# Five tables selected for all tiles and seven for tiles 2 and 3, with 70 gathers, in a recommendation tower

### What does this kernel compute?

```python
e = jnp.stack([tbl_0[ids[:, 0]], ..., tbl_25[ids[:, 25]]], axis=1)
combined = jnp.concatenate([dense[:, None, :], e], axis=1)
interactions = jnp.einsum('bfd,bgd->bfg', combined, combined)
iu, ju = jnp.triu_indices(27, k=1)
z = jnp.concatenate([dense, interactions[:, iu, ju]], axis=1)
h = jnp.concatenate([z, dense], axis=1)
h = jnp.maximum(h @ W_top1 + b_top1, 0.0)     # 607 x 512
h = jnp.maximum(h @ W_top2 + b_top2, 0.0)     # 512 x 256
y = h @ W_top3
```

### What does the change do?

Two tables leave the early kind, and three join the late kind (one of them was gathered for every tile), so that there are twelve hot tables: five early and seven late. The gathers become 21, 21, 14 and 14, 70 in all; in tile 3 the fourteen tables make an even count, and the gather of one table for all samples goes. The first Gram product is put into the selection of the sixth table. The late ids are spread for tiles 2 and 3 alone, the dense rows of the first weights are loaded one table later and into the place of the second layer's weights, the clearing of the Gram bank and a cast move on VectorE, a late selection waits for its comparisons one by one, and there are 40 products to keep TensorE busy in place of 48.

```diff
-HOT_FROM = [0, 0, 0, 0, 0, 0, 0, 2, 2, 2, 2]
+HOT_FROM = [0, 0, 0, 0, 0, 2, 2, 2, 2, 2, 2, 2]
-SPREAD = [2, 4, 7, HOT]
+SPREAD = [2, 4, EARLY, 7, HOT]
-GROUPS.append([range(a, b) for a, b in ((0, 4), (4, DUOS), (DUOS, DUOS + 1), (DUOS + 1, DUOS + 5), (DUOS + 5, 2 * DUOS),
-                                        (2 * DUOS, 2 * DUOS + 1))])
-LAST_HALF_GROUPS = 3, 6
+GROUPS.append([range(a, b) for a, b in ((0, 4), (4, DUOS), (DUOS, DUOS + 4), (DUOS + 4, 2 * DUOS - 1), (2 * DUOS - 1, 2 * DUOS))])
+LAST_HALF_GROUPS = 2, 5
-KEEP_WARM = 48
+KEEP_WARM = 40
...
# VectorE, ahead of the first comparison
             nc.vector.memset(ones16[:, :], 1.0)
+            nc.vector.memset(p_gram[:, :], 0.0).then_inc(s_clear, 1)
             dve.wait_ge(s_ids_first, 16)
             nc.vector.tensor_copy(ids16_first[:, :], ids_first[:, :]).then_inc(s_ids16_first, 1)
-            dve.wait_ge(s_ids_rows, 16)
-            nc.vector.tensor_copy(ids16[:, :], ids_rows[:, :]).then_inc(s_ids16, 1)
...
             nc.vector.tensor_copy(idb[0:HP, 0, :], p_tr[0][0:HP, :]).then_inc(s_idb_first, 1)
+            dve.wait_ge(s_ids_rows, 16)
+            nc.vector.tensor_copy(ids16[:, :], ids_rows[:, :]).then_inc(s_ids16, 1)
...
# TensorE, behind the early selections and groups of tile 0
+            select(5, 0, 4)
+            gram(0, 0)
+            select(5, 4, HR)
+            gram(0, 1)
+            select(5, HR, HR + 2)
+            turn_group(1, 0)
+            gram(0, 2)
+            select(5, HR + 2, HR + 5)
+            gram(0, 3)
+            select(5, HR + 5)
+            turn_group(1, 1)
+            select(6, 0, HR)
+            layer1_dense(0)
+            select(6, HR)
+            turn_all_pairs(0)
+            turn_group(1, 2)
+            layer1_first(0)
             select(7, 0, HR)
-            for part in range(GRAM_PARTS):
-                gram(0, part)
-                select(7, HR + 2 * part, HR + 2 * part + 2)
...
+            turn_group(1, 3)
+            turn_group(1, 4)
+            turn_group(1, 5)
+            select(9, 0, 6)
+            gram(1, 0)
...
             turn_group(2, 2)
             turn_group(2, 3)
-            layer1_others(1)
+            layer2(1, 0)
             gram(2, 0)
-            layer2(1, 0)
             layer2(1, 1)
             gram(2, 1)
             turn_group(3, 0)
...
             keep_warm(p_hot, KEEP_WARM, 64)
             turn_all_pairs(2)
-            turn_group(3, 2)
             layer1_first(2)
             gram(3, 0)
             layer1_others(2)
             gram(3, 1)
+            turn_group(3, 2)
             layer2(2, 0)
             layer2(2, 1)
             turn_group(3, 3)
             turn_group(3, 4)
-            turn_group(3, 5)
             layer2(2, 2)
             layer2(2, 3)
```

More of the change, by code:

```diff
@@ L47 @@
 DUOS = (NT - LAST) // 2
-assert LAST + 2 * DUOS + 1 == NT
-GROUPS.append([range(a, b) for a, b in ((0, 4), (4, DUOS), (DUOS, DUOS + 1), (DUOS + 1, DUOS + 5), (DUOS + 5, 2 * DUOS),
-                                        (2 * DUOS, 2 * DUOS + 1))])
-LAST_HALF_GROUPS = 3, 6
+assert LAST + 2 * DUOS == NT
+GROUPS.append([range(a, b) for a, b in ((0, 4), (4, DUOS), (DUOS, DUOS + 4), (DUOS + 4, 2 * DUOS - 1), (2 * DUOS - 1, 2 * DUOS))])
+LAST_HALF_GROUPS = 2, 5
 SHIFTS = (F - 1) // 2
@@ L67 @@
 PIECES_READ = [1, 3, 4]
-KEEP_WARM = 48
-AFTER_HOT = [[], [("group", 0, 0)], [("group", 0, 1)], [("dense",)], [("group", 0, 2)], [("group", 0, 3), ("group", 0, 4)], []]
+KEEP_WARM = 40
+AFTER_HOT = [[], [("group", 0, 0)], [("group", 0, 1)], [("dense",), ("group", 0, 2)], [("group", 0, 3), ("group", 0, 4), ("group", 0, 5)]]
 ITEMS = []
@@ L75 @@
     ITEMS += [("hot", _i)] + AFTER_HOT[_i]
-ITEMS += [("group", 1, 0), ("group", 1, 1), ("group", 1, 2), ("hot", 7), ("group", 1, 3), ("group", 1, 4)]
-ITEMS += [("hot", 8), ("group", 2, 0), ("hot", 9), ("group", 2, 1), ("hot", 10)]
+ITEMS += [("group", 1, 0), ("hot", 5), ("group", 1, 1), ("hot", 6), ("group", 1, 2), ("hot", 7), ("hot", 8)]
+ITEMS += [("group", 1, 3), ("group", 1, 4), ("group", 1, 5), ("hot", 9), ("group", 2, 0), ("hot", 10), ("group", 2, 1), ("hot", 11)]
 ITEMS += [("group", 2, g) for g in range(2, len(GROUPS[2]))]
@@ L85 @@
     _turned += _item[0] != "hot"
-BY_VECTOR = [("group", 3, 1), ("group", 3, 3), ("group", 3, 5)]
+BY_VECTOR = [("group", 3, 1), ("group", 3, 3)]
 EYE, B1 = 0, P
@@ L121, in of_last @@
 def of_last(n):
-    half, duo = (0, n) if n < DUOS else (1, n - DUOS - 1)
-    return (None, LAST + 2 * DUOS) if n == DUOS else (half, LAST + 2 * duo)
+    half, duo = divmod(n, DUOS)
+    return half, LAST + 2 * duo
 def pair_rows():
@@ L160, in build @@
         idx = sb("idx", [P, T, NT], i32)
-        cell = sb("cell", [P, 2, 2 * DUOS + 1], i32)
-        row = sb("row", [P, 2 * DUOS + 1], i32)
+        cell = sb("cell", [P, 2, 2 * DUOS], i32)
+        row = sb("row", [P, 2 * DUOS], i32)
         dense_rows = sb("dense_rows", [P, T, D])
@@ L191, in build @@
         pairs = sb("pairs", [KP, PC, P])
-        w1s = sb("w1s", [P, 2 + PC, H1])
+        w1s = sb("w1s", [P, PC, H1])
         w1d = sb("w1d", [P, H1])
         w2s = sb("w2s", [P, N1, H2])
+        w1d_parts = w2s[:, :, :].rearrange("p k n -> p (k n)").rearrange("p (k n) -> p k n", n=H1)
         b2s = sb("b2s", [P, H2])
@@ L277, in spread_ids @@
                 a, b = SPREAD[n : n + 2]
-                rows_of = bass.AP(ids_half.tensor, ids_half.offset + (a - 2) * B, [[0, P], [B, b - a], [1, B]])
-                sp.dma_start(idb[:, a:b, :], rows_of).then_inc(s_idb[n], 16)
+                first = hot_columns(a).start
+                rows_of = bass.AP(ids_half.tensor, ids_half.offset + (a - 2) * B + first, [[0, P], [B, b - a], [1, B - first]])
+                sp.dma_start(idb[:, a:b, first:], rows_of).then_inc(s_idb[n], 16)
             sp.dma_start(idx[:, :, :], ids.rearrange("(t p) f -> p t f", p=P)).then_inc(s_ids, 16)
@@ L297, in _ @@
             for i in range(RAWS, HOT):
-                sp.wait_ge(s_tr, hot_done(i - RAWS))
+                if i - RAWS < EARLY:
+                    sp.wait_ge(s_tr, hot_done(i - RAWS))
+                else:
+                    sp.wait_ge(s_low, 2 * (i - RAWS + 1))
                 load_hot(i)
-                if i == RAWS:
-                    sp.dma_start(w1s[:, 0:2, :], w1[0 : 2 * D, :].rearrange("(k p) n -> p k n", p=D)).then_inc(s_w1d_in, 16)
+                if i == 3:
                     spread_ids(2)
[L303 to L306, removed]
+                elif i == 4:
+                    sp.dma_start(w1d_parts, w1[0 : 2 * D, :].rearrange("(k p) n -> p k n", p=D)).then_inc(s_w1d_in, 16)
+                elif i == 5:
+                    spread_ids(3)
+                    sp.dma_start(w1s[0:KP, 0, :], w1_pairs[:, 0, :]).then_inc(s_w1p, 16)
+                elif i == 6:
+                    for c in range(1, PC):
+                        sp.dma_start(w1s[0:KP, c, :], w1_pairs[:, c, :]).then_inc(s_w1p, 16)
+                elif i == 8:
+                    sp.wait_ge(s_w1d, 1)
                     sp.dma_start(w2s[:, :, :], w2_rows).then_inc(s_w2, 16)
@@ L345, in copy_out @@
                     half, f = of_last(GROUPS[t][g][0])
-                    if half is None:
-                        return copy(xt[:, t, :, 1 + f], bank[:, 0:P])
                     size = 2 * len(GROUPS[t][g])
@@ L413, in _ @@
             for i in range(EARLY):
-                if i == EARLY - 2:
+                if i == EARLY - 1:
                     upper(EARLY)
-                elif i == EARLY - 1:
-                    upper(EARLY + 1)
                 copy_here("hot", i)
@@ L420, in _ @@
                     copy_here(*item)
+            upper(6)
             act.wait_ge(s_small, 16)
             copy_here("group", 1, 0)
+            copy_here("hot", 5)
+            upper(7)
             copy_here("group", 1, 1)
+            pick(0, 0, PC)
+            copy_here("hot", 6)
+            upper(8)
+            pairs_out(0)
             copy_here("group", 1, 2)
+            relu(0, range(N1))
             copy_here("hot", 7)
             upper(9)
[L428 to L431, removed]
             copy_here("hot", 8)
             upper(10)
-            relu(0, range(N1))
+            copy_here("group", 1, 3)
+            copy_here("group", 1, 4)
+            copy_here("group", 1, 5)
+            copy_here("hot", 9)
+            upper(11)
             copy_here("group", 2, 0)
@@ L438, in _ @@
             pairs_out(1)
-            copy_here("hot", 9)
+            copy_here("hot", 10)
             copy_here("group", 2, 1)
-            copy_here("hot", 10)
+            relu(1, range(N1))
+            copy_here("hot", 11)
             copy_here("group", 2, 2)
             copy_here("group", 2, 3)
-            relu(1, range(N1))
             copy_here("group", 3, 0)
@@ L448, in _ @@
             pairs_out(2)
+            relu(2, range(N1))
             copy_here("group", 3, 2)
-            relu(2, range(N1))
             copy_here("group", 3, 4)
```

(68 more changed lines are left out.)

### What did one profiled run look like?

The page is one execution under the profiler, slowest core; times in us unless marked ns, Lnnn a source line. Parts: engine busy times, 40 slices in busy tenths (PEclk is TensorE's granted clock), DMA queues, the critical chain, the costliest instruction groups (busy, mean ns, idle before and its releaser), DMA issues.

```text
span 108.7 us, 3605 instructions
## 1 busy us (share of the span) xinstructions
PE 101.1 (93%) x1560; PEld 68.0 (63%) x1560; DVE 65.5 (60%) x193; ACT 36.9 (34%) x68; POOL 68.7 (63%) x72
## 2 busy tenths in 40 slices
PE   5999999899997999998999999997999999979990
PEld 1324445344443544547889888896997878958970
DVE  3299999979599999987609992260000360039122
ACT  0600041506063053844439833235452032411320
POOL 0768677777777777787777777776777776000000
PEclk9999999999999999999999999999999999999999
DMA  3879999999999779735417422212113212100000
GB/s 38 245 194 166 256 246 268 241 345 232 229 222 219 199 204 265 224 77 154 119 48 201 91 57 71 53 51 58 48 54 75 53 50 54 30 0 6 0 0 0
DMA packets 7494, 13.97 MB, mean 129 GB/s; under 512 B 2472, under 2 KB 3889, under 8 KB 7478
## 3 DMA queue, kind: packets, MB, share of 16 engines
q1 hardware_dynamic: 4720, 8.92, 32.4%
q0 software_dynamic: 2176, 4.46, 16.7%
q10 hardware_dynamic: 582, 0.36, 1.3%
HBM read 13.72 MB, written 0.01 MB: 126 GB/s over the span
## 4 chain that ended last, share of the span: by engine, by line
PE 71%; DMA 13%; DVE 7%; ACT 5%; issue 1%; ACTq 1%; SPq 0%; DVEq 0%
PE p_hot L672 19%; PE p_h L672 11%; PE p_gram L711 11%; PE p_h L748 10%; DMA raw<-table 9%; PE p_h L777 7%; PE p_tr L693 6%; DMA ids_rows<-hot_ids 3%; PE p_h L730 2%; PE p_pair L736 2%; DVE onehot L514 2%; ACT xt L355 2%; PE p_hot L783 2%; DVE rest L523 1%; PE p_hot L748 1%
## 5 line engine op out<-in xcount | busy, mean ns | idle before, releaser
L325 POOL DMA_INDIRECT rows<-table,idx x53 | 54.3, 1025 | 18.5 <-issue 15.5
L552 DVE STREAM_TRANSPOSE zs<-p_gram 128x864 f32<-128x864 f32 (+4 forms) x10 | 6.4, 688 | 21.2 <-PE p_gram L711 21.2
L333 POOL DMA_INDIRECT rows<-stack,row x15 | 14.2, 946 | 4.6 <-issue 4.6
L514 DVE TENSOR_SCALAR onehot<-idb,hot_row 125x512 bf16<-125x512 f16 x40 | 14.9, 373 | 0.0
L355 ACT COPY xt<-p_hot 128x512 f32<-128x512 f32 (+1 forms) x7 | 6.8, 969 | 20.6 <-PE p_hot L672 20.6
L711 PEld LDWEIGHTS p_gram<-xt 128*27 128x27 f32 x1024 | 10.7, 104 | 3.9 <-issue 2.3
L711 PE MATMUL p_gram<-xt 128*27 128x27 f32 x1024 | 12.6, 192 | 0.4 <-ACT xt L355 0.3
L748 PE MATMUL p_h<-pairs,w1s 117*128 117x128 f32 x84 | 11.7, 281 | 0.7 <-ACT pairs L455 0.4
L353 ACT COPY xt<-p_tr 128x512 f32<-128x512 f32 (+1 forms) x14 | 9.1, 671 | 6.5 <-PE p_tr L693 6.5
L672 PE MATMUL p_hot<-onehot,low 125*128 125x512 bf16 (+1 forms) x56 | 11.3, 342 | 0.0
L748 PEld LDWEIGHTS p_h<-pairs,w1s 117*128 117x128 f32 x84 | 10.2, 191 | 1.3 <-ACT pairs L455 0.6
(11 more groups left out here) (66 smaller groups left out, 117.4 us busy)
## 6 DMA issues: line engine op xcount, KB each, us to landing
raw<-table SPq DMA_DIRECT2D x10, 448.0 KB
rows<-table,idx POOLq DMA_INDIRECT x53, 5.5
w1s<-w SPq DMA_DIRECT2D x3, 234.0 KB
raw<-table SPq DMA_DIRECT2D x10, 52.0 KB
w1s<-w SPq DMA_DIRECT2D x1, 512.0 KB, 10.1
idb<-ids_half SPq DMA_DIRECT2D x1, 512.0 KB, 12.5
w2s<-w SPq DMA_DIRECT2D x1, 512.0 KB, 5.7
raw<-table SPq DMA_DIRECT2D x2, 224.0 KB
```

Of the source, the lines that this page charges most:

```text
L325: pool.indirect_dma_start(rows[:, ROW0[t] + j, :], None, tables[TABLES[j]], bass.IndirectOffsetOnAxis(ap=idx[:, t, j : j + 1], axis=0),).t ...
L333: pool.indirect_dma_start(rows[:, ROW0[T - 1] + LAST + n, :], None, stack, bass.IndirectOffsetOnAxis(ap=row[:, n : n + 1], axis=0),).then_ ...
L514: nc.vector.tensor_scalar(onehot[i % 2][:, k, cols], idb[0:HP, i, cols], hot_row[:, k : k + 1], None, ALU.is_equal).then_inc(s_onehot, 1)
```

### What were the times without the change?

| | before |
|---|---|
| time, median of 3 runs (range) | 111.69 us (110.58 to 112.05) |
| the profiled execution: its time, its span | 110.47 us, 108.7 us |
| busy: PE, DVE, ACT, POOL | 101.1, 65.5, 36.9, 68.7 us |
| share of the chain that ended last: PE, DMA, DVE, ACT | 71%, 13%, 7%, 5% |
| DMA: moved, mean rate | 13.97 MB, 129 GB/s |

### Faster or slower?

New time over old: 1.073, so slower.

| | before | after |
|---|---|---|
| time, median of 4 runs (range) | 111.13 us (109.69 to 112.05) | 119.16 us (117.72 to 121.48) |
| the profiled execution: its time, its span | 110.47, 108.7 us | 121.48, 119.7 us |
| busy: PE, DVE, ACT, POOL | 101.1, 65.5, 36.9, 68.7 us | 99.0, 65.8, 39.6, 76.8 us |
| share of the chain that ended last: PE, POOL, DMA | 71%, none, 13% | 40%, 30%, 8% |
| mean granted clock of TensorE | 0.999 | 0.957 |

The change makes the kernel slower: the ratio is 1.073, with an interval of 1.059 to 1.088.

The account below looks back on a forecast made before the run. The prediction took TensorE as the limit before the last tile and GpSimd's gathers as what the end hangs on. It summed 111.69 - 0.35 + 0.5 to about 111.8 us, range 110.4 to 113.6.

Parts of the forecast that it names:

- Five tables of the first kind and seven of the second save 4.7 us of TensorE work.: Selections on TensorE: 39.4 against 44.1 us, 4.7 us less; first kind 5.20 us each, second kind 1.92.
- The gathers run back to back at 1.25 us each, so two more put the last issue at 93.6 us.: GpSimd's gathers, without a gap to close: last issue at 93.6 instead of 91.10 us, landing at 96.1.
- half a microsecond: Gathers beside late selections' VectorE work: some take 1.42 instead of 0.95 us, with three more such tables; 0.5 us added.
- the cleared Gram bank: Clearing on VectorE, moved ahead of the gathers: gives back part of their lengthening, with no size of its own.
- TensorE is ahead by tile 3's first group and idles there for the gathers, so the end hangs on GpSimd.: Last tile: TensorE waits for the 60th gather, landing at 83.6 us; the same transposes ran at 82.78 before.
- From that group to the second half of the last Gram product 14.96 us, less 1.2.: TensorE in the last tile: 14.96 us less about 1.2, so this half starts near 97.4 instead of 97.74 us.
- Behind that nothing changes.: From the second half of the last Gram product to the kernel's end: no change.
- The strongest way to slower: the late tables stretch their gathers, 114.7 us.: Seven late tables each stretch two gathers by 0.47 us: last landing 3 us later, 114.7 us; chance of slower 0.19.

### Why was the prediction wrong?

The prediction expected no change, about 111.8 us: what TensorE saves would turn into waiting for the last gathers. The kernel became 7.3% slower, and two causes were shown, each of which is enough for a loss by itself.

- The prediction passed over the first. The change exchanges two casts at the head of VectorE's program; VectorE then loses most of its pause at the start, and one or more of GpSimd's second to fourth gathers take 3 to 10 us instead of 0.95. The changed head alone makes the kernel before 6.4% slower; with the casts exchanged and nothing else it takes 116.19 instead of 110.25 us, and between the shortest runs, 114.16 instead of 108.78. With the old head in the changed kernel the early gathers take at most 1.36 us again, and the loss falls from 7.3% to 4.7%.
- The second is the new order of TensorE's work and of what it waits for: it makes up these 4.7%, which are left without any long gather. With the transpose of the second Gram product moved ahead of the twelfth table's comparisons as well, 1.7% are left.

As 6.4% and 4.7% make more than the 7.3% of both, the two losses overlap. The steps of the prediction:

- *Five tables of the first kind and seven of the second save 4.7 us of TensorE work.* Right in kind and near in size: with the old head the selections keep TensorE busy for 48.8 us instead of 53.0, although some of them ran at a lower clock, and all its work takes 97.5 instead of 101.1.
- *The gathers run back to back at 1.25 us each, so two more put the last issue at 93.6 us.* This step failed: the last issue is at 99.87 us. With the old head it is at 92.79, so count and rate were right; the assumption that the early gathers keep their length was not. The prediction looked for VectorE's effect on gathers only beside the late tables, where it added half a microsecond, and of the changed head it counted only the cleared Gram bank, as a small gain.
- *TensorE is ahead by tile 3's first group and idles there for the gathers, so the end hangs on GpSimd.* This step failed too, with and without the stall. After the change TensorE turns this group at 93.58 us, 3.7 us after its last row landed (87.38 + 2.5). With the old head it turns it at 87.08, some 4 us after the landing (80.30 + 2.5 = 82.8). TensorE was behind by then and not ahead; the saved 4.7 us had been spent earlier. After the change 8.9 us went into four waits for rows of tiles 0 and 1, all before 55 us, because the stalled gathers bring them later and the new order asks for some of them sooner; the last of these rows also took 7.16 us to land, against 4.9 at most before in 44 to 60 us. With the old head no gather is waited for in the profiled execution, but ScalarE and VectorE are: 2.7 us for the copy that follows VectorE's transpose of tile 1's Gram product, 2.3 and 1.6 us for ScalarE's copies, the longest two of which (1.4 and 1.2 us) stand behind its conversions of late tables; and 3.2 us of gaps within Gram products that no wait in the trace explains.
- *From that group to the second half of the last Gram product 14.96 us, less 1.2.* It was 108.75 - 93.58 = 15.2 us after, and 101.77 - 87.08 = 14.7 with the old head: of the 1.2 us that were deducted, 0.3 came with the old head and none after the change.
- *Behind that nothing changes.* Right: 10.95 against 10.96 us.
- *The strongest way to slower: the late tables stretch their gathers, 114.7 us.* That VectorE would lengthen gathers was right and the place wrong, and the 114.7 us did not come of it: with the old head a gather of the first three tiles takes 1006 ns on average, against 1025 before.

Of the 4.7% that are left with the old head, most goes with one place: VectorE transposed the second Gram product behind the comparisons of the twelfth table, and with that transpose alone moved ahead of them TensorE's wait fell from 2.67 to 0.60 us and the ratio from 1.047 to 1.017. The remaining 1.7% stay open; the longest execution of that kernel shows two waits for gathered rows, 3.8 us in all, at 38 and 44 us, and gaps within Gram products as above. Waits can also cost clock: after the change the mean granted clock is 0.67 in 48 to 58 us, around two waits of 2.9 and 2.7 us, so that TensorE fell to its lower level of 1.2 GHz for a part of it, and eight steps take 1.94 us there instead of 1.20. Before, it was 1.00 in these us, the level of 2.4 GHz. Not every wait did so: behind one of 2.8 us, up to 83.33, the clock stayed at 1.00.

That the long gather ends with VectorE's activity was shown by a pause, in one run: with VectorE held for 3.03 us ahead of the second comparison, the stalled gather ended 0.82 us after VectorE stopped, and without it 4.7 us later, 0.83 us after VectorE's next stop. A stop is not the only way out: with the two casts exchanged alone, two long gathers ended 0.13 us after a run of eight comparisons, while VectorE went on with other work. VectorE and GpSimd share a way into the on-chip memory, as the Trainium skill has it (SBUF — State Buffer, "Who interferes with whom"): some VectorE instructions take the shared pair of ports whole, and GpSimd, which must write the descriptors of its gathers, is blocked meanwhile. The traces agree in kind, though none of them shows the ports. What they do not settle is which request wins: before the change, gathers that began at 6.98 and 8.23 us passed in 0.95 us beside the very same comparisons, which then took 2.36 us for eight instead of the 2.17 of the stalled runs; and with the pause the gather was still held from 6.93 to 9.33 us, when VectorE had finished its comparisons and ran operations on two tensors.

### What carries over to other kernels?

Closing a pause of VectorE was not free here, with GpSimd issuing gathers beside it: read the length of each gather in the stretch where VectorE becomes dense, not only their number and mean. A saving on the busiest engine counts only up to the next thing that it must wait for, so before a new order is priced, each wait of it has to be checked against when its data lands and what stands ahead of it on the helping engines. Work that another engine needs next goes ahead of work that is only prepared.

### What did the runs show of the hardware?

A gather on GpSimd, 0.95 us as a rule, took up to 10.34 us beside a dense run of VectorE, across 26 VectorE instructions and not just one. In four kernels the last held gather ended 0.56 to 0.83 us after VectorE stopped. Gathers did also get through within such a run: at 10.25 us after the change, where eight comparisons took 2.52 us instead of 2.17, and with the casts exchanged alone at 7.50 and 12.01 us, 0.13 us after eight comparisons that had taken 2.17.
